# One feature moved from one-hot picking to gathering, and the first gathers freed of landing waits, in a DLRM tower

## The edit

Eleven features are picked in place of twelve. The twelfth, a table of 1250 rows, joins the gathered ones, which are now fifteen: three groups of 4 features x 32 samples, one of 2 features x 64 samples, and one of 1 feature x 128 samples, in 30 indirect DMAs in place of 28. The first 14 gathers wait only for a GpSimd memset that now stands ahead of each gather; from the fifteenth on each also waits for the landing of the third one ahead, which before held from the fourth on. The order of turns between picks is set anew (there is one pick step fewer), and the last bank of spread ids holds one feature.

```diff
--- before.py
+++ after.py
@@ -14,7 +14,7 @@
 P = 128
 CORES = 8
 
-PICKED = 12
+PICKED = 11
 
 
 GROUP_SIZE = 2
@@ -40,10 +40,11 @@
 STORE_ENDS = (64, 128, 224, 256)
 LOAD_ENDS = (128, 224, 256)
 
-TURNS_AFTER = (0, 2, 2, 2, 2, 1, 0)
+TURNS_AFTER = (0, 2, 2, 3, 3, 1)
 
 
 AHEAD = 3
+FREE_GATHERS = 14
 
 
 WARM_UP = 2
@@ -396,16 +397,15 @@
             nc.gpsimd.tensor_tensor(idx[:, :], ids_in[:, 0, :], ids_in[:, 1, :], ALU.add).then_inc(idx_ready, 1)
             pool.wait_ge(idx_ready, 1)
             for g in range(len(plan)):
-                if g:
-
-                    pool.wait_ge(gather_made, g)
-                if g >= AHEAD:
+                if g >= FREE_GATHERS:
 
                     pool.wait_ge(gathered[g - AHEAD], 16)
+                nc.gpsimd.memset(made[:, :], 0.0).then_inc(gather_made, 1)
+
+                pool.wait_ge(gather_made, g + 1)
                 nc.gpsimd.indirect_dma_start(
                     rows[:, g, :], None, gather_table, bass.IndirectOffsetOnAxis(idx[:, g:g + 1], 0),
                 ).then_inc(gathered[g], 16)
-                nc.gpsimd.memset(made[:, :], 0.0).then_inc(gather_made, 1)
 
         @block.tensor
         def _(pe):
@@ -569,7 +569,7 @@
                 last = nc.tensor.matmul(id_bank(j // 2)[:, j % 2 * samples:(j % 2 + 1) * samples],
                                         feature_ones[:, j:j + 1].to_broadcast([picks, P]), pick_ids_f[:, :],
                                         start=True, stop=True)
-                if j % 2:
+                if j % 2 or j == picks - 1:
                     last.then_inc(ids_spread, 1)
             for step in early:
                 fill(step)
@@ -627,8 +627,9 @@
             def spread_rows(k):
 
                 act.wait_ge(ids_spread, k + 1)
-                nc.scalar.copy(id_rows[:, 2 * k:2 * k + 2, :].rearrange("p j s -> p (j s)"),
-                               id_bank(k)[:, 0:2 * samples]).then_inc(id_rows_ready, 1)
+                end = min(2 * k + 2, picks)
+                nc.scalar.copy(id_rows[:, 2 * k:end, :].rearrange("p j s -> p (j s)"),
+                               id_bank(k)[:, 0:(end - 2 * k) * samples]).then_inc(id_rows_ready, 1)
 
             def mark_rows(k):
```

## The program it belongs to

```python
e = jnp.stack([tbl_0[ids[:, 0]], ..., tbl_25[ids[:, 25]]], axis=1)      # 2048 x 26 x 128
sd = jnp.einsum('bfd,bd->bf', e, dense)
ss = jnp.einsum('bfd,bgd->bfg', e, e)
z = jnp.concatenate([dense, sd, ss[:, iu, ju]], axis=1)                 # 128 + 26 + 325
h = jnp.concatenate([z, dense], axis=1)                                 # 607
h = jnp.maximum(h @ W_top1 + b_top1, 0.0)                               # 512
h = jnp.maximum(h @ W_top2 + b_top2, 0.0)                               # 256
y = h @ W_top3                                                          # 1
```

## Baseline

| | |
|---|---|
| time, median of 3 runs | 92.22 us (92.14 to 92.33) |
| profiled execution, its own time | 92.05 us |
| its span on the slowest core | 90.3 us (cores 87.7 to 90.3) |
| TensorE matmul busy | 83.8 us (93%) |
| TensorE weight load busy | 74.9 us (83%) |
| VectorE busy | 38.9 us (43%) |
| ScalarE busy | 30.5 us (34%) |
| GpSimd busy | 36.2 us (40%) |
| granted clock, all cores | 0.999 to 1.000 |
| DMA | 12.18 MB, mean 135 GB/s |

### Its profile

How to read it: one execution, slowest core, us unless ns; L and a number is a source line. 1 busy time by engine, 2 the same in 40 slices (tenths; PEclk the granted TensorE clock), 3 DMA queues, 4 the chain that set the end, 5 groups by cost and what they waited for, 6 DMA issues and landing times.

```text
span 90.3 us, 1394 instructions; the slowest of 8 cores (87.7 to 90.3 us)
## 1 busy us (share of the span) xinstructions
PE 83.8 (93%) x492; PEld 74.9 (83%) x492; DVE 38.9 (43%) x102; ACT 30.5 (34%) x67; POOL 36.2 (40%) x65
## 2 busy tenths in 40 slices
PE   2958999999999999999999999989999789999981
PEld 2947888888888888888888888879999679998960
DVE  1699992394394097000000003027888465212131
ACT  4570000420350170009000905007787876401310
POOL 3674198768588735846767223210000000000000
PEclk9999999999999999999999999999999999999999
DMA  0699104476686785777669599741064224630000
GB/s 18 69 305 358 53 0 160 133 260 185 158 201 194 267 166 205 137 244 149 225 92 309 90 285 253 180 98 42 7 89 77 31 79 84 101 79 16 0 0 0
DMA packets 9209, 12.18 MB, mean 135 GB/s; under 512 B 5606, under 2 KB 6611, under 8 KB 9202
## 3 DMA queue, kind: packets, MB, share of 16 engines
q1 hardware_dynamic: 8162, 10.22, 41.4%
q0 software_dynamic: 896, 1.84, 9.9%
q10 hardware_dynamic: 144, 0.03, 0.2%
HBM read 11.22 MB, written 0.87 MB: 134 GB/s over the span
## 4 chain that ended last, share of the span: by engine, by line
PE 64%; DMA 14%; issue 10%; ACT 4%; SPq 4%; DVE 2%; ACTq 0%
PE turn_ps L446 28%; PE gram_ps L481 14%; DMA wd<-w_dense 8%; PE gram_ps L446 8%; DMA staged<-tbl 6%; PE layer_ps L497 5%; PE gram_ps L506 4%; ACT turned L622 2%; PE turn_ps L497 1%; SPq L368 1%; PE gram_ps L515 1%; ACT gram L603 1%; PE layer_ps L491 1%; PE gram_ps L457 1%; DVE wd L740 1%
## 5 line engine op out<-in xcount | busy, mean ns | idle before, releaser
L405 POOL DMA_INDIRECT rows<-gather_table,idx x28 | 30.4, 1087 | 21.0 <-DMA rows<-gather_table,idx 13.9
L446 PE MATMUL turn_ps<-one_hot,staged 128*128 128x256 f32 x124 | 30.2, 407 | 1.3 <-DMA staged<-tbl 1.3
L446 PEld LDWEIGHTS turn_ps<-one_hot,staged 128*128 128x128 f32 x124 | 25.3, 206 | 5.4 <-DMA staged<-tbl 1.6
L706 DVE TENSOR_SCALAR one_hot<-id_rows,row_of 128x512 f32<-128x512 f32 x54 | 21.9, 482 | 9.4 <-issue 5.8
L446 PE MATMUL gram_ps<-one_hot,staged 128*128 128x256 f32 x92 | 20.4, 379 | 0.0
L446 PEld LDWEIGHTS gram_ps<-one_hot,staged 128*128 128x128 f32 x92 | 17.2, 190 | 2.2
L481 PE MATMUL gram_ps<-turned 128*123 128x108 f32 x128 | 14.8, 273 | 1.5 <-ACT turned L622 1.0
L481 PEld LDWEIGHTS gram_ps<-turned 128*123 128x123 f32 x128 | 14.1, 187 | 2.0 <-ACT turned L622 1.4
L622 ACT COPY turned<-turn_ps 128x512 f32<-128x512 f32 (+3 forms) x10 | 7.0, 737 | 25.7 <-issue 16.2
L603 ACT COPY gram<-gram_ps 27x108 f32<-27x108 f32 x32 | 11.1, 347 | 8.6 <-PE gram_ps L481 8.1
L603 DVE COPY gram<-gram_ps 27x108 f32<-27x108 f32 x32 | 11.2, 350 | 6.0 <-PE gram_ps L481 4.6
(11 more groups left out here) (40 smaller groups left out, 32.9 us busy)
## 6 DMA issues: line engine op xcount, KB each, us to landing
staged<-tbl SPq DMA_DIRECT2D x6, 640.0 KB
staged<-tbl SPq DMA_DIRECT2D x6, 512.0 KB, 7.6
wp<-w_pairs SPq DMA_DIRECT2D x3, 234.0 KB
wd<-w_dense SPq DMA_DIRECT2D x2, 256.0 KB
w2s<-w SPq DMA_DIRECT2D x4, 128.0 KB
rows<-gather_table,idx POOLq DMA_INDIRECT x28, 4.3
gram_scratch<-gram SPq DMA_DIRECT2D x2, 169.0 KB
gram_scratch<-gram SPq DMA_DIRECT2D x1, 253.5 KB
```

Of the source, the lines that this page charges most:

```text
L405: nc.gpsimd.indirect_dma_start(rows[:, g, :], None, gather_table, bass.IndirectOffsetOnAxis(idx[:, g:g + 1], 0),).then_inc(gathered[g], 16)
L446: last = nc.tensor.matmul(ps[:, at * samples:(at + 1) * samples], staged[j % STAGES][0:pick_rows[j], t, :], one_hot(k)[0:pick_rows[j], t, ...
L706: last = nc.vector.tensor_scalar(one_hot(k)[0:tall, t], id_rows[0:tall, j0:j0 + count, :], row_of[tiles][0:tall, t:t + 1], None, ALU.is_equal)
```

## Expected

TensorE, busy 93% of the span, was taken to bound the kernel, so work removed ahead of the pair products counts: 4.33 - 0.22 + 0.1 = 4.2 us. Expected 88.2 us from 92.22 us, within 86.9 to 90.0 us.

## Measured

Run time went down by 5.1%.

| | before | after |
|---|---|---|
| time, median | 92.18 us (91.96 to 92.33, 4 runs) | 87.47 us (87.28 to 87.64, 4 runs) |
| ratio | | 0.949, 95% interval 0.9458 to 0.9522 |
| span of the slowest core | 90.3 us | 85.8 us |
| spans of all cores | 87.7 to 90.3 us | 83.3 to 85.8 us |
| TensorE matmul busy | 83.8 us | 79.5 us |

The change makes the kernel 4.7 us faster.

A forecast was written before the change was run, and what follows sets the result against it.

The forecast's parts named there:

- The pick's matmuls, 4.33 us off TensorE: Picking ahead of the pair products: dropping the 1250-row feature's ten tiles removes twenty records from the chain, saving 4.33 us.
- Two more transposes, 0.22 us on: TensorE ahead of the pair products: two added transposes cost 0.22 us, as four took 0.44 us on the chain.
- One id-spread matmul less, 0.1 us off: TensorE ahead of the pair products: one id-spread matmul goes too, saving perhaps 0.1 us.
- The sum: TensorE ahead of the pair products: 4.33 - 0.22 + 0.1 = 4.2 us saved; stages behind keep their shapes.
- The last gathers should still land ahead of need: GpSimd's last gathers: slack shrinks by 4.2 us and about 2.7 us, dropped landing waits return some; still in time.
- issued earlier it will probably just wait there longer, or cost the first marks up to 1 us: Opening, fourth gather, 3.97 us during VectorE's marking: issued earlier, probably a longer wait or up to 1 us on marks.
- The alternative by which it would be slower, at 93 us: Free gathers crowd first tables, TensorE starves 2 us; late gathers delay pair products 3 us; slower by over 0.2%: 4%.

## Looking back

### Why the prediction was right, and where it missed

The prediction was 88.2 us in 86.9 to 90.0 us, and the kernel took 87.47 us. The main cause of the outcome is the one forecast: 20 of 216 records of one-hot matmuls (a float32 matmul leaves two) are gone from TensorE ahead of the pair products, worth 4.3 us of the 4.7 us. It has a condition that was seen only as an unlikely alternative: the gathers must be over, or nearly, when the pair products begin. The change meets it by its free first gathers, which don't wait for the landing of the third gather before them; with these waits put back, 3.8 us of the 4.7 us are lost.

- **The pick's matmuls, 4.33 us off TensorE.** Right. The records of the last feature took 4.32 us in the chain, and there are twenty fewer of them. With nine of ten tiles of that feature left out of the old kernel, its table load cut and the gathers freed, the kernel took 88.72 us against 92.39 us, where 3.89 us were expected.
- **Two more transposes, 0.22 us on.** Right: the turns ahead of the pair products have 23 records in place of 21, about 0.11 us each.
- **One id-spread matmul less, 0.1 us off.** Wrong on the core that sets the time. The spread ended before the first table landed, and TensorE waited for that table anyway, 1.26 us before and 1.34 us after.
- **A term left out: the drain of the last pick.** TensorE stood 0.44 us before the pair products until VectorE had emptied the last pick's bank. In the new order a turn follows the last pick and covers it; 0.13 us is left, so 0.31 us is won. The old kernel with a turn moved there showed 0.22 us in its trace; its time, 92.07 against 92.14 us, can't resolve that.
- **The sum.** From the end of the opening (first four picks) to the pair products the slowest core took 36.16 us before and 31.75 us after: 4.41 us, which is 4.32 - 0.22 + 0.31. All 8 cores agree, with 36.15 to 36.20 us before and 31.73 to 31.75 us after. Forecast was 4.2 us, but 88.2 us was given as the time, which is only 4.0 us off; the range covered the rest. The opening itself varies by core, ending at 21.3 to 23.8 us in both kernels, and ended 0.07 us earlier on the slowest one. What the medians show beyond 4.48 us is within the ratio's interval of 0.3 us either way.
- **"The last gathers should still land ahead of need", with the two gathers and TensorE's earlier arrival set against slack.** True of this kernel, but the reason was mis-sized. The deadline was taken to be the last gather's own transpose, at 72.4 us before. Two earlier ones bind. The last weight load waits for a late gather, and the first store of products stands behind it on SyncE. With the landing waits put back that store went out at 61.85 us, TensorE had a hole of 2.54 us, and the kernel took 91.24 us (89.8 to 90.9 us in its fastest three executions); with the last two weight loads no longer waiting for late gathers, this hole went away on cores 0 to 3. And gathers issued during the pair products stop the copies: with five useless ones added the kernel took 93.18 us (92.5 us in the fastest) in place of 87.47 us, with a copy gap of 3.6 us on a core of the second die.
- **The fourth gather, "issued earlier it will probably just wait there longer, or cost the first marks up to 1 us".** Wrong on both counts. Issued at 8.51 us with no pause before it, it took 1.00 us, and so did those behind it, all amid VectorE's marks, which took 9.67 us for 24 in place of 9.59 us. After a pause for a landing the same point costs 3.6 to 5.1 us, on every core. Stepping over it is most of what the free start does: with six free gathers in place of fourteen the kernel took 87.88 us and the slowest core issued its last gather at 54.41 us.
- **The alternative by which it would be slower, at 93 us: crowded tables and late gathers.** The tables were not crowded: with the free gathers alone the kernel took 92.14 us against 92.14 us. The late gathers are real, and come with the landing waits kept: 91.24 us.

The parts of the change don't add up, then. The free gathers alone gain nothing (92.14 us), eleven picked features in place of twelve alone gain 0.9 us (91.24 us), and both gain 4.7 us (87.47 us). The old kernel could afford late gathers because TensorE reached the pair products only at 59.95 us, when the last gather had been issued at 58.05 us. Taking 4.4 us off TensorE moved the pair products into the gathers' time.

What stays open is how a gather in flight holds up a copy. ScalarE and VectorE stop together, while TensorE's records go on and GpSimd issues every 1.33 us without a gap; the trace names no releaser. A late signal from TensorE to both would fit, but was not isolated, and neither was the gather told apart from the memset ahead of it. Nor is it shown why cores 4 to 7 are hit and 0 to 3 hardly. The old kernel with one turn moved has the same split: core 0 issued its last gather 2.28 us into the pair products and its copies had no gap, while core 7, with its last at 1.27 us into them, had a gap of 1.25 us. It is not one chip's oddity: the runs that show it (the landing waits put back, the same with the last two weight loads freed, and five more gathers) were on three different chips.

### What to carry to other kernels

When you take time off the bound engine, everything behind it comes sooner by that much: list what must be finished by then, and not only for the consumer that names it. Here a load queue with a wait in the middle carried a late gather's delay into a store, and gathers overlapped with a stage that they had all but preceded. A run that takes off only the bound engine's work shows the next deadline at once (here the dense weights, for which TensorE waited up to 2.70 us when nine tiles of a pick were left out), and a change that is worth nothing alone may be what lets another one pay.

### What the runs showed of the hardware

- **GpSimd against VectorE's marks.** VectorE makes 24 marks back to back from about 4.5 to 14.1 us. A GpSimd instruction that came after a pause of 1.7 to 3.4 us, amid these marks, stood until they were done, on all 8 cores: the gather of the kernel before began at 9.8 to 11.2 us, took 3.7 to 5.1 us (3.97 us on the slowest core) and ended 0.8 us behind the last mark, and with the landing waits put back a memset of 128x1 took 3.6 to 4.7 us and ended within 0.1 us of it. Without a pause, gathers took 1.00 us, and VectorE's 24 marks 9.67 us in place of 9.59 us. The Trainium skill, "Advanced Engine Details and Errata", section "VectorE Performance Modes", says that the second SBUF port of VectorE is shared with GpSimd and that the two block each other in two-port modes. The trace agrees for the instruction after the pause (3.97 us), and not for those issued back to back (1.00 us), so the measurement decides: being blocked depends on more than VectorE's being busy. In which mode the marks ran, no run shows.
- **Gathers and other engines' copies.** Five gathers of 64 KB each, issued during the pair products, opened a gap of 3.57 us between VectorE's copies on one core of the second die and cost 5.7 us in the median, 5.0 us in the fastest execution.
- **A hole costs twice.** After a hole of 2.54 us TensorE's granted clock fell to 0.50 (1.2 GHz), and eight products took 1.72 us in place of 1.01 us. The Trainium skill, "TensorE: Matmul & The Clock Gate", section "What's actually happening", says that the engine's default is the throttled state and that activity releases it; by that rule the 0.50 behind the hole is what an engine gets that was idle, and the trace agrees. The holes of 0.56 and 0.45 us that the kernel after has left in its pair products cost no clock.
- **A slow opening under a full clock reading.** Busy time by stretch, the kernel after, core 5:

```profile
12.00:13.00 1.00, 1.00 (x4) 0.80 (x4) 1.00 (x4) 0.00 (x0) 0.99 (x2) 1.00 0.03 8
13.00:14.00 1.00, 1.00 (x6) 0.88 (x5) 1.00 (x3) 0.00 (x0) 0.74 (x1) 1.00 0.28 29
```

  In each microsecond TensorE has only 3 or 4 records of the picking in work up to 13 us, and 6 or 7 from then on. A record lasts 634 ns (median) between 7 and 12 us and 379 ns between 14 and 20 us, and the records start about 0.44 us apart in place of 0.21 us. That is about a factor of two, as between 2.4 and 1.2 GHz, yet the granted clock reads 1.00 throughout. The opening's spread between cores (it ends at 21.3 to 23.8 us) comes from when the first picking matmul starts (5.7 to 7.1 us) and how long this slow stretch lasts. Its cause was not isolated.
